# Router columns beside the identity in the transposes, and a three-pass down projection with y gated on ScalarE in the late groups

**Profile.** One profiled execution on the slowest core, in us unless ns is written; L12 is line 12 of the kernel. 1 busy time (PEld: TensorE's weight loads), 2 busy tenths in 40 slices (PEclk: granted clock), 3 DMA queues, 4 the chain that ended last, 5 costly groups with the idle time before them and its releaser, 6 DMA issues.

```text
span 390.5 us, 6995 instructions
## 1 busy us (share of the span) xinstructions
PE 329.7 (84%) x2012; PEld 294.5 (75%) x2012; DVE 217.3 (56%) x508; ACT 170.0 (44%) x287; POOL 157.5 (40%) x180
## 2 busy tenths in 40 slices
PE   0699999999987966488475289999999899999995
PEld 0478888878877956478474189999999888888884
DVE  5967598569969914158220034445444318786572
ACT  6854854746655505334230045556555532111110
POOL 3301127787630867305667524455444540000000
PEclk9989999899999998689986569999999999999999
DMA  6897463759941444114444334444442126995202
GB/s 219 180 315 154 95 176 116 208 128 306 214 141 55 126 122 149 67 57 122 137 151 138 118 98 142 131 135 128 149 135 78 72 91 254 385 281 172 72 29 79
DMA packets 36066, 57.79 MB, mean 148 GB/s; under 512 B 7232, under 2 KB 22592, under 8 KB 36032
## 3 DMA queue, kind: packets, MB, share of 16 engines
q1 hardware_dynamic: 26768, 30.02, 25.5%
q0 software_dynamic: 9264, 27.34, 23.4%
HBM read 33.14 MB, written 24.20 MB: 147 GB/s over the span
## 4 chain that ended last, share of the span: by engine, by line
PE 62%; another core or an unknown queue 15%; DVE 9%; ACT 5%; issue 4%; DMA 3%; POOLq 0%; DVEq 0%; SPq 0%; ACTq 0%; POOL 0%
PE ps L1193 14%; PE ps L1195 13%; PE ps L1194 13%; PE ps_d L1220 11%; PE ps_r L1237 3%; PE ps_d L1401 2%; PE ps L1357 2%; PE ps L1401 2%; PE ps_d L1357 1%; DMA xg<-y_rows 1%; PE ps_t L1248 1%; DVE front L747 1%; DVE front L754 1%; DVE works L1111 1%
## 5 line engine op out<-in xcount | busy, mean ns | idle before, releaser
L1193 PE MATMUL ps<-w_hi,parts 128*128 x288 | 91.7, 318 | 28.3 <-issue 11.6
L425 POOL DMA_INDIRECT x_slots<-base,slot_i x64 | 69.4, 1085 | 61.6 <-issue 41.1
L1194 PE MATMUL ps<-w_hi,parts 128*128 x288 | 84.9, 295 | 1.2 <-issue 1.2
L1195 PE MATMUL ps<-w_lo,parts 128*128 x288 | 84.9, 295 | 0.4 <-issue 0.4
L1193 PEld LDWEIGHTS ps<-w_hi,parts 128*128 128x128 f32 x288 | 58.3, 202 | 32.1 <-issue 31.9
L1194 PEld LDWEIGHTS ps<-w_hi,parts 128*128 128x128 f32 x288 | 58.6, 203 | 2.2 <-issue 2.2
L1195 PEld LDWEIGHTS ps<-w_lo,parts 128*128 128x128 f32 x288 | 58.4, 203 | 1.1 <-issue 1.1
L1193 PE MATMUL ps<-x_hi,w_hi 128*128 128x512 f32 x128 | 55.5, 433 | 0.8 <-DVE x_lo L998 0.8
L1220 PE MATMUL ps_d<-w_down,works 128*128 128x256 f32 x240 | 55.7, 380 | 0.2 <-DVE works L1111 0.2
L1194 PE MATMUL ps<-x_hi,w_lo 128*128 128x512 f32 x128 | 52.7, 412 | 0.0
L1195 PE MATMUL ps<-x_lo,w_hi 128*128 128x512 f32 x128 | 52.5, 410 | 0.0
(11 more groups left out here) (135 smaller groups left out, 499.4 us busy)
## 6 DMA issues: line engine op xcount, KB each, us to landing
xg<-x_slots SPq DMA_DIRECT2D x72, 129.0 KB
w_lo<-w_all POOLq DMA_DIRECT2D x9, 512.0 KB, 5.8
front<-y_rows SPq DMA_DIRECT2D x9, 512.0 KB, 5.8
x<-x_t SPq DMA_DIRECT2D x16, 256.0 KB, 3.9
xg<-w_all POOLq DMA_DIRECT2D x8, 512.0 KB, 8.4
out<-base SPq DMA_DIRECT2D x16, 256.0 KB, 2.8
xg<-y_rows SPq DMA_DIRECT2D x7, 512.0 KB, 4.7
x_slots<-zeros SPq DMA_DIRECT2D x1, 1024.0 KB, 8.4
```

Source lines behind the costliest of these rows:

```text
L425: nc.gpsimd.indirect_dma_start(x_slots, bass.IndirectOffsetOnAxis(ap=slot_i[:, k, r * RT + t:r * RT + t + 1], axis=0), base[:, rows_at(g) ...
L1193: nc.tensor.matmul(out, x_hi, w_hi, start=start, stop=False, skip_group_check=True)
L1194: nc.tensor.matmul(out, x_lo, w_hi, start=False, stop=False, skip_group_check=True)
L1195: return nc.tensor.matmul(out, x_hi, w_lo, start=False, stop=stop, skip_group_check=True)
```

**Old kernel.**

| what | value |
|---|---|
| median of 3 runs | 392.36 us |
| profiled execution: time, span | 392.27 us, 390.5 us |
| TensorE busy | 329.7 us (84%) |
| VectorE busy | 217.3 us (56%) |
| ScalarE busy | 170.0 us (44%) |
| GpSimd busy | 157.5 us (40%) |
| share of TensorE in the chain that ended last | 62% |
| share of another core or an unknown queue in that chain | 15% |

**Task.**

```python
c = initial_state[:, None, :] + jnp.cumsum(jax.nn.relu(x) * 0.001, axis=1)
x1 = x + diff(floor(c)) / 0.001
shared = jax.nn.silu(xf @ w1) * (xf @ w3) @ w2
s = jax.nn.sigmoid(concat([xf, tf], -1) @ router_W)        # tf: one row of cond for each batch
topk_idx = top_k(s + router_bias, 2)
gates = s_sel / (s_sel.sum(axis=1, keepdims=True) + 1e-09)
y = einsum('enh,ehc->enc', gelu(einsum('nc,ech->enh', xf, W1e)), W2e)
out = x1 + (shared + sum of gates * y over the two chosen experts) / 3
```

**Modification.** The identity gets the router's columns beside it (`mix`: router of channel half 0, identity, router of half 1), so that one fp32 matmul of 136 columns gives rows and logits; `logits` goes. Rows go to two PSUM banks and are copied by tile. In the late groups the hidden tile is split by ScalarE (`hid_hi`) and GpSimd (`hid_lo`) and `down` becomes three passes, the last block aside; the gate half of the next group's first block is done ahead of the last down block. SiLU waits for the gate half alone. ScalarE scales y by the gates, and VectorE adds it in two operations of 512 columns.

```diff
+        wd_hi, wd_lo = [parts[:, 2 * n:2 * n + 2, :].rearrange("p n s -> p (n s)") for n in (0, 1)]
+        hid_hi, hid_lo = parts[:, 4:6, :], parts[:, 6:8, :]
...
+            sp.dma_start(mix[:, 0:E], router_w[:, 0, :]).then_inc(s_mix, 16)
+            sp.dma_start(mix[:, LW:LW + E], router_w[:, 1, :]).then_inc(s_mix, 16)
...
+            for g in range(NS, NG):
+                for b in range(SB - (g == NG - 1)):
+                    pool.wait_ge(s_hhi, (g - NS) * SB + b + 1)
+                    nc.gpsimd.tensor_tensor(hid_lo[:, b % 2, :], hid_of(g, b), hid_hi[:, b % 2, :].bitcast(F32),
+                                            ALU.subtract).then_inc(s_hlo, 1)
...
             def copy_rows(g, r):
+                for t in range(2):
+                    n = TT * g + 2 * r + t
+                    act_e.wait_ge(s_xt, n + 1)
...
+                    nc.scalar.activation(base[:, rows_at(g) + 2 * r + t, :], ps_row[t][:, 0:RW],
+                                         ACT.Copy).then_inc(s_xev, 1)
...
             def silu(g, b):
-                act_e.wait_ge(s_up, g * SB + b + 1)
+                act_e.wait_ge(s_gup, g * SB + b + 1)
...
-                    elif b == SB - 1 and g + 1 < NG:
-                        split(g + 1)
+                    else:
+                        if b == SB - 1 and g + 1 < NG:
+                            split(g + 1)
+                        if (g, b) != (NG - 1, SB - 1):
+                            hid_rounded(g, b)
+                        for n in UNITS_AT.get((g, b), ()):
+                            gate_y(n)
...
+                        nc.scalar.activation(row, row, ACT.Copy, scale=gate[:, k, 2 * u + t:2 * u + t + 1]
+                                             ).then_inc(s_ygate, 1)
...
+                nc.scalar.activation(hid_hi[:, b % 2, :], hid_of(g, b), ACT.Copy).then_inc(s_hhi, 1)
...
             def unit(n):
...
+                dve.wait_ge(s_ygate, 4 * (n + 1))
+                tile = base[:, at:at + 2, E:E + C]
+                chosen_y = yv[par].rearrange("p (t k) c -> p t k c", t=2)
+                nc.vector.tensor_tensor(tile, chosen_y[:, :, 0, :], tile, ALU.add).then_inc(s_cmid, 1)
+                dve.wait_ge(s_cmid, n + 1)
+                nc.vector.tensor_tensor(tile, chosen_y[:, :, 1, :], tile, ALU.add).then_inc(s_comb, 1)
...
             def down(g, b):
...
+                    else:
+                        last = three(dst, hid_hi[:, b % 2, toks], hid_lo[:, b % 2, toks], wd_hi[:, cols],
+                                     wd_lo[:, cols], first, b == SB - 1)
...
             def to_rows(g, r):
...
+                    nc.tensor.matmul(ps_row[t][:, 0:LW], x1k[g % 4][:, 0, toks], mix[:, 0:LW], start=True, stop=True)
+                    nc.tensor.matmul(ps_row[t][:, LW:RW], x1k[g % 4][:, 1, toks], mix[:, E:LW + E],
+                                     start=True, stop=True).then_inc(s_xt, 1)
...
             def shared(g):
...
+                elif g == 3:
+                    to_rows(4, 0)
                 up(g, 1)
...
+                elif g == 1:
+                    to_rows(2, 0)
+                elif g == 3:
+                    to_rows(4, 1)
                 up(g, 2)
...
                 elif g == 3:
-                    to_rows(4, 0)
+                    to_rows(5, 0)
...
+                    to_rows(2, 1)
+                elif g == 3:
+                    to_rows(5, 1)
+                down(g, 1)
...
+                down(g, 2)
+                if g == 1:
+                    to_rows(3, 0)
+                elif NS <= g < NG - 1:
+                    pe.wait_ge(s_xlo, g + 2)
+                    up(g + 1, 0)
+                down(g, 3)
+                if g == 1:
+                    to_rows(3, 1)
```

More of the change, by code:

```diff
@@ L46, in build_spiking_moe @@
     CW = C + 2
+    RW = C + 2 * E
+    LW = P + E
     DT = 0.001
@@ L84, in build_spiking_moe @@
         cond = sb("cond", [P, CC, NB])
-        cond_rw = sb("cond_rw", [P, CC, NB, E])
         cond_logit = sb("cond_logit", [P, NB, E])
         mask = sb("mask", [P, W])
-        ident = sb("ident", [P, P])
+        mix = sb("mix", [P, LW + E])
+        ident = mix[:, E:LW]
         earlier = sb("earlier", [P, P])
-        count = sb("count", [P, P])
-        count_p = sb("count_p", [P, P])
+        count = sb("count", [P, LONGEST])
+        count_p = sb("count_p", [P, LONGEST])
         first_e = sb("first_e", [P, E + 1])
@@ L214, in build_spiking_moe @@
         s_up = sem("up_done")
+        s_gup = sem("gate_half_up_done")
         s_act = sem("silu_made")
         s_hid = sem("hidden_made")
+        s_hhi = sem("hidden_hi_made")
+        s_hlo = sem("hidden_lo_made")
         s_wdown = sem("w_down_loaded")
+        s_wdhi = sem("w_down_hi_made")
+        s_wdlo = sem("w_down_lo_made")
         s_down = sem("down_done")
@@ L238, in build_spiking_moe @@
         CONSTS, GATE_STEPS = 21, 12
+        UNITS_AT = {(NS, 2): (0,), (NS, 3): (1,), (NS + 1, 0): (2,), (NS + 1, 1): (3, 4), (NS + 1, 2): (5,),
+                    (NS + 1, 3): (6,), (NS + 2, 0): (7,), (NS + 2, 1): (8, 9), (NS + 2, 2): (10,),
+                    (NS + 2, 3): (11,), (NS + 3, 0): (12,), (NS + 3, 1): (13,), (NS + 3, 2): (14,),
+                    (NS + 3, 3): (15,)}
         def after(engine, semaphore, value):
@@ L598, in beside @@
                         round_up(3, 1)
+                    elif at == 2:
+                        copy_rows(2, 0)
                     elif at == 3:
@@ L603, in beside @@
                         make_rates(4, 1)
+                    elif at == 6:
+                        copy_rows(2, 1)
                     elif at == 7:
                         split(2)
+                        copy_rows(3, 0)
                         round_up(4, 0)
                         round_up(4, 1)
-                        copy_rows(2, 0)
+                        copy_rows(3, 1)
                         split_w(5)
-                        copy_rows(2, 1)
                 elif g == 2:
@@ L626, in beside @@
                         round_up(5, 1)
-                        copy_rows(3, 1)
                         split_w(8)
                 elif g == 3:
-                    if at == 2:
+                    if at == 0:
+                        copy_rows(4, 0)
+                    elif at == 2:
+                        copy_rows(4, 1)
                         split_w(9)
@@ L635, in beside @@
                     elif at == 5:
-                        copy_rows(4, 0)
+                        copy_rows(5, 0)
                     elif at == 6:
                         round_up(6, 0)
+                        copy_rows(5, 1)
                     elif at == 7:
@@ L652, in shared, with gate_y, hid_rounded @@
                         beside(g, 2 * b + 1)
-                    elif b == SB - 1 and g + 1 < NG:
-                        split(g + 1)
+                    else:
[5 more added lines that the diff above has]
+                            gate_y(n)
+            def gate_y(n):
+                u = UNIT_AT[n]
+                act_e.wait_ge(s_gate, GATE_STEPS)
+                act_e.wait_ge(s_yv[n % YR], 16 * (n // YR + 1))
+                for k in range(2):
+                    for t in range(2):
+                        row = yv[n % YR][:, 2 * t + k, :]
+                        nc.scalar.activation(row, row, ACT.Copy, scale=gate[:, k, 2 * u + t:2 * u + t + 1]
+                                             ).then_inc(s_ygate, 1)
+            def hid_rounded(g, b):
+                act_e.wait_ge(s_hid, g * SB + b + 1)
+                if g == NS and b < 2:
+                    act_e.wait_ge(s_edn, STEPS)
+                else:
+                    act_e.wait_ge(s_down, g * SB + b - 1)
+                nc.scalar.activation(hid_hi[:, b % 2, :], hid_of(g, b), ACT.Copy).then_inc(s_hhi, 1)
             def experts_beside(s):
@@ L667, in experts_beside @@
                     copy_rows(6, 0)
+                elif s == 4:
+                    copy_rows(6, 1)
                 elif s == 5:
-                    copy_rows(6, 1)
+                    copy_rows(7, 0)
                 elif s == 6:
+                    copy_rows(7, 1)
                     scores(3)
-                    copy_rows(7, 0)
-                elif s == 8:
-                    copy_rows(7, 1)
                 elif s == 24:
@@ L699, in experts @@
                         nc.scalar.activation(y_sb[(s - 3) % YB], ps[3][:, :], ACT.Copy).then_inc(s_ey, 1)
+                    if s == STEPS:
+                        act_e.wait_ge(s_eup, STEPS)
+                        act_e.wait_ge(s_wdown, 16)
+                        nc.scalar.activation(wd_hi, w_down[:, :], ACT.Copy).then_inc(s_wdhi, 1)
                     if s == STEPS + 2:
@@ L785, in keep_logits @@
             def keep_logits(r):
+                rows = slice(rows_at(2 * r), rows_at(2 * r) + RT)
                 dve.wait_ge(s_clc, 1)
-                dve.wait_ge(s_logit, 2 * (r + 1))
+                dve.wait_ge(s_xev, 2 * TT * (r + 1))
```

(107 more changed lines are left out.)

65 lines of the change are left out of this document (28 added, 37 removed).

**After the run.** Change in run time: +3.2%.

The changed kernel is slower: a median of 405.35 us (400.84 to 408.39, 10 runs) against 391.49 us (387.89 to 393.22, 10 runs) for the kernel before; ratio 1.0316, 95% interval 1.0257 to 1.0374. The profiled execution took 406.38 us, 3 us over that mean, with a span of 404.6 us, 14.1 us over the 390.5 us of before.

A forecast was written before the change was run, and what follows sets the result against it. The prediction took TensorE to bound both places where the change acts: 392.4 us less 4.8 us (late groups) and 3.7 us (early groups) gives about 384 us, 8 times in 10 between 378.5 and 389.5 us.

The forecast's parts named there:

- TensorE bounds the late groups, so three passes give 4.8 us.: Late groups: TensorE never pauses, so fifteen down blocks in three passes, each 0.32 us shorter, take 4.8 us off.
- The size of a block: Late groups: a three-pass down block of 12 passes, about 0.12 us each, takes about 1.41 us, 0.32 us less.
- The step to the end: Late groups: the 4.8 us saved in down blocks lies on the path that sets the kernel's end.
- The gating moved to ScalarE gives nothing by itself.: Late groups: moved gating and wider additions free VectorE, which is not the limit there, so they give nothing by themselves.
- 4.3 us less in the early groups, 4 to 8 us with pauses and clock.: Before the experts: joint rows and logits take 10.0 us instead of 14.3 us; pauses and clock make it 4 to 8.
- the pauses and the clock: Early groups: a 0.75 us row-copy pause may go, and one or two slow-clock dips of about 1.6 us each.
- The experts' first half may swallow half of it.: Experts' first half: it waits for transfers, which may swallow half the early gain of 4 to 8 us; 3.7 us taken.
- The way to slower: Waits for the next group's rest of x and early rows stop TensorE some 3 us a group: 396 us; slower 0.07.

**Why the prediction was wrong.**

The forecast of 384 us took 4.8 us off the late groups and 3.7 us off the early ones. In the profiled executions the late groups took 11.5 us more, the early ones 0.8 us more and the experts between them 1.8 us more.

**The main cause.** The late groups were slowed by the order of the work on VectorE and ScalarE, not by its amount. ScalarE rounds the hidden tile of a block and then gates y; VectorE adds that y and only then makes the next hidden tile, for which the next rounding waits. This ring takes 4.39 us for a block, a quarter of the shared expert's width (5.99 us for one where the y of two units, 256 tokens each, is added), more than TensorE's 4.2 us. At a group's end it meets a second one: the next group's first hidden tile stands behind the sum of the last group, that behind the last down block, that behind the next group's gate half, that behind the rest of x (the low part of its split), and that behind the last hidden tile; this step takes 7.6 us. Two steps of 4.39 us, one of 5.99 us and this one make 22.4 us a group, against 18.1 us before. A block took 4.52 us before, so the ring with one unit only ate part of the three passes' gain; the loss is some 1.5 us at the block with two units and 3.1 us at the group's end. With the very same operations, and only the additions and the group's sum moved behind the next hidden tile on VectorE, the kernel took 393.1 us, 1.003 of the kernel before instead of 1.032. Either partner taken out helped too: 389.8 us without the rounding and the three passes, 395.6 us with the gates back on VectorE.

**"TensorE bounds the late groups, so three passes give 4.8 us."** The size of a block was right: its 12 passes start 0.12 us apart, 1.41 us in all. The step to the end failed: TensorE's time counts only as long as the engines that feed it keep up, and a three-pass block needs a hidden tile that has gone VectorE, ScalarE, GpSimd, where before it came straight from VectorE. Even with the additions and the sum moved a group took 18.7 us, no less than the 18.1 us with down in plain fp32; TensorE's one pause in such a group was 1.31 us, for the rest of x. In that kernel and in the one with the gates on VectorE, VectorE's additions were held up by GpSimd's subtraction (1.78 us instead of 0.69 us, 1.5 us instead of 0.48 us); how much of the remaining gap to TensorE's 16.8 us of work a group that explains was not separated.

**"The gating moved to ScalarE gives nothing by itself."** True alone: with it and down in plain fp32 the kernel took 389.8 us, ratio 1.0007. What was missed is that gating and rounding stand in one queue, so that together they close a ring that neither closes alone.

**"4.3 us less in the early groups, 4 to 8 us with pauses and clock."** The sizes were right. Rows and logits of half a group together take 0.92 us, against 0.91 us forecast, and the third group's sum starts at 84.07 us instead of 92.59 us: 8.5 us sooner. How much of that came from the pauses and the clock was not separated. TensorE, changed kernel, such a half:

```profile
52.30 0.39 PE L1301 MATMUL ps_t<-mix,x 128*128 128x136 f32 x2
52.53 0.39 PE L1302 MATMUL ps_t<-mix,x 128*128 128x136 f32 x2
52.76 0.40 PE L1301 MATMUL ps_r<-mix,x 128*128 128x136 f32 x2
52.99 0.40 PE L1302 MATMUL ps_r<-mix,x 128*128 128x136 f32 x2
53.22 3.62 PE L1283 MATMUL ps_d<-w_down,works 128*128 128x256 f32 x16
```

**"The experts' first half may swallow half of it."** Wrong place. The experts took 202.5 us before and between 203.3 and 204.7 us in the changed kernel and the six others made from it, whenever they began; they handed on what came. (The 1 to 2 us more of that stretch were not traced to a cause; they are also there without the rounding of the down weights, 203.7 us.) The gain was lost in the fourth group: being early, ScalarE reached the splitting of an expert weight chunk before its transfer had landed (88.2 us; before the change it came there at 92.76 us and found it done), stood 3.9 us in front of that group's SiLU and row copies, and TensorE stood 3.6 us behind it (in the kernel with only the additions moved, the trace names ScalarE's row copy as what ended that pause, 3.58 us). Here is the wait in the changed kernel's ScalarE, then what followed from it on TensorE:

```profile
88.22 1.06 ACT L547 ACTIVATE w_hi<-xg 128x1024 fp32r<-128x1024 f32 x1 [3.85 <-DMA xg<-w_all]
```

```profile
91.14 0.79 PE L1301 MATMUL ps_t<-mix,x 128*128 128x136 f32 x2 [3.64 <-issue]
```

With all of the late part undone and only the router part left, the kernel took 394.5 us; with that splitting moved behind the second SiLU and the row copies it took 384.9 us, 1.5% under the kernel before (interval 0.978 to 0.992). That is 9.6 us, more than the 4.4 us of the wait itself. Part of the rest is a later stop of VectorE in the fourth group, 7.6 us in both the changed kernel and the one with the router part alone, which the kernel with the chunk moved doesn't have (no idle time over 1.5 us on VectorE in that group). What held VectorE there is not shown, and the place of the splitting isn't enough to bring it about: two kernels with the same early program, the one with down in plain fp32 and the one with only the additions moved, ran without it, and their fourth group's sum began at 109.5 and 109.1 us instead of 113.3 us. So, by that difference, some 4 us of the 9.6 us may not belong to the splitting. This move together with the new order in the late groups was not run.

**The way to slower.** The rival (396 us; slower was given 7 chances in 100) said that the next group's gate half, moved ahead, would wait for the rest of x behind ScalarE's gating and rounding, and that this would stop TensorE for some 3 us a group. It named the right engine and a wait that is there: 0.56 us and 1.34 us in the two groups. The longer pause, 3.20 us in each, it did not have: it stands before the third down block, for the split hidden tile that the ring brings late. The groups lost 4.3 us and 6.25 us; in the second the granted clock was 0.86 on average, and after the pauses passes of the gate half took 0.63 us instead of 0.39 us. The chance given to it was too small.

**What to carry to other kernels.**

Before work is moved to an idle engine, follow one block through every engine's program order: if A waits for B's result of this block and B for A's of the same block, the block takes the sum of the steps, however low each engine's share of busy time is. Such a ring can be opened by order alone: put the consumer of the slow result behind the next block's producer, as moving the additions and the sum did here for 10.2 us. Look at the seams between groups too: here they cost more than the blocks. And where one engine comes early, look for what it now reaches too soon: a transfer that it used to find done becomes a wait in front of everything behind it.

On pauses that repeat, the Trainium skill ("Perfetto Trace Analysis", Optimization Strategy) says that they can mean too little SBUF or PSUM for the next tile to be allocated. Here order was enough to remove most of them: no buffer was added, and the 22.4 us of a group became 18.7 us.

**What the runs showed of the hardware.**

VectorE and GpSimd held each other up. In the kernel with the additions and the sum moved, an addition of 512 columns with both inputs in SBUF takes 0.69 us, but 1.78 us when it starts 0.1 to 0.5 us after GpSimd has begun to subtract. VectorE:

```profile
344.82 0.69 DVE L1089 TENSOR_TENSOR base<-front,base 128x512 f32<-128x512 f32 x1
345.43 1.78 DVE L1087 TENSOR_TENSOR base<-front,base 128x512 f32<-128x512 f32 x1
347.25 0.69 DVE L1089 TENSOR_TENSOR base<-front,base 128x512 f32<-128x512 f32 x1
```

GpSimd, the same time:

```profile
344.93 1.74 POOL L521 TENSOR_TENSOR parts<-works,parts 128x512 fp32r<-128x512 f32 x1 [3.33 <-ACT parts L708]
```

The addition begun at 345.43 us ends at 347.21 us, 0.54 us after the subtraction (346.67 us), and GpSimd's own 1.28 us became 1.74 us beside the addition begun at 344.82 us. With the gates on VectorE one fused operation in a unit took up to 1.50 us instead of 0.48 us. The Trainium skill ("SBUF — State Buffer", Who interferes with whom) says that a VectorE instruction with two SBUF inputs contends with a GpSimd instruction that reads SBUF; these traces agree. In the changed kernel itself the additions kept their 0.69 us, since they came when GpSimd was not subtracting; so this is not the cause of its loss.
